# Seven products in place of eight for twenty row tiles of a gated MLP, with the later tables laid one stage later

## The edit

Row tiles 4 to 13 of gate and of up (20 in all) are taken two at a time. The two tiles, the two halves of the features and the two halves of the tokens make a 2 x 2 by 2 x 2 block product, which Strassen's scheme (in Winograd's form) makes from seven block products of six matmuls instead of eight. Four sums of the input blocks (T) are made once; four sums of the weight blocks (Q) are made by GpSimd for every pair of row tiles, and ScalarE and GpSimd split them into high and low parts. The sums of the products are made partly in PSUM, where a product is added onto another, and partly by VectorE. The buffers for this (QH, QL, TH, TL, Q, p1, u2, u3, G) lie where the octonion tables go, so these are now loaded only once the last hidden rows are made, 16 GU transfers ahead of each weight block of the down stage, and DN behind the last one. On the host the weight blocks are laid in another order.

```diff
+QUAD0 = 2
+PAIRS = 2 * (NJ // 2 - QUAD0)
+PAIR0 = IN_BLOCKS + 2 * QUAD0
...
+        QH = sb("QH", [P, 2, 2 * D], F32R, mlp)
+        QL = sb("QL", [P, 2, 2 * D], F32R, mlp)
+        TH = sb("TH", [P, 4, 2, SEQ], F32R, mlp)
+        TL = sb("TL", [P, 4, 2, SEQ], F32R, mlp)
+        Q = sb("Q", [P, 4, 2 * P], F32, mlp)
+        p1 = sb("p1", [P, 2, SEQ], F32, mlp)
+        u2 = sb("u2", [P, SEQ], F32, mlp)
+        u3 = sb("u3", [P, SEQ], F32, mlp)
+        G = sb("G", [P, 2, 2, SEQ], F32, mlp)
...
+        B11, B12 = (0, 2, 0), (0, 2, 1)
+        B21, B22 = (2, 4, 0), (2, 4, 1)
...
+            FIRST_DOWN = IN_BLOCKS + NJ
+            for n in range(IN_BLOCKS + 2, FIRST_DOWN + 2):
+                load_w(n)
+            sync.wait_ge(c12_ps, PAIRS)
+            sync.wait_ge(h_made, 3 * (PAIRS // 2))
+            sync.wait_ge(h11_made, PAIRS // 2)
...
-            loads = STREAM - IN_BLOCKS - 2
...
+            for g in range(OCT // 2):
+                for i in (2 * g, 2 * g + 1):
+                    for k in range(OCT):
+                        load_gu(i, k)
+                load_w(FIRST_DOWN + 2 + g)
+            load_w(STREAM - 1)
+            for m, i, lo, hi in hidden_rows():
+                for k in range(OCT):
+                    load_dn(m, i, lo, hi, k)
...
+            pool.wait_ge(lo2, TILES)
+            for kt in range(2, KT):
+                pool.tensor_tensor(hraw[:, 6 + kt, :], f(AH[:, kt, :]), f(AL[:, kt, :]), ALU.add
+                                   ).then_inc(x_high, 1)
+            pool.wait_ge(x_low, 2)
+            pool.wait_ge(x_high, 2)
+            pool.tensor_tensor(t_sum(2), x_sum(B22), x_sum(B12), ALU.subtract).then_inc(t3_made, 1)
+            split_w(IN_BLOCKS + 2)
+            split_w(IN_BLOCKS + 3)
...
+            def weight_sums(t, s):
+                w = wraw[:, pair_slot(s), :]
+                a11, a12, a22, a21 = (w[:, 2 * P * i:2 * P * (i + 1)] for i in range(4))
+                n = 2 * t + s + IN_BLOCKS
+                pool.wait_ge(w_in[pair_slot(s)], 16 * (t + w_loads(IN_BLOCKS + s)))
+                pool.wait_ge(q_lo, pair_of(t, s))
+                pool.tensor_tensor(Q[:, 0, :], a21, a22, ALU.add)
+                pool.tensor_tensor(Q[:, 2, :], a11, a21, ALU.subtract).then_inc(q_step, 1)
+                pool.wait_ge(q_step, 2 * pair_of(t, s) + 1)
+                pool.tensor_tensor(Q[:, 1, :], a22, Q[:, 2, :], ALU.subtract).then_inc(q_step, 1)
+                pool.wait_ge(q_step, 2 * pair_of(t, s) + 2)
+                pool.tensor_tensor(Q[:, 3, :], a12, Q[:, 1, :], ALU.subtract).then_inc(q_made, 1)
+            def pair_lo(t, s):
+                slot = pair_slot(s)
+                pool.wait_ge(q_hi, pair_of(t, s) + 1)
+                pool.tensor_tensor(QL[:, slot, :], Q[:, :, :].rearrange("p i n -> p (i n)"), f(QH[:, slot, :]),
+                                   ALU.subtract).then_inc(q_lo, 1)
+                pool.wait_ge(w_hi, 2 * t + s + IN_BLOCKS + 1)
+                pool.tensor_tensor(WL[:, slot, 0:6 * P], wraw[:, slot, 0:6 * P], f(WH[:, slot, 0:6 * P]),
+                                   ALU.subtract).then_inc(w_lo, 1)
+            weight_sums(QUAD0, 0)
+            pair_lo(QUAD0, 0)
+            weight_sums(QUAD0, 1)
+            with pool.Fori(QUAD0, NJ // 2 - 1) as t:
+                pair_lo(t, 1)
+                weight_sums(t + 1, 0)
+                pair_lo(t + 1, 0)
+                weight_sums(t + 1, 1)
+            pair_lo(NJ // 2 - 1, 1)
...
+            def q_hi_of(t, s, used):
+                slot = pair_slot(s)
+                act.wait_ge(q_made, pair_of(t, s) + 1)
+                if used is not None:
+                    act.wait_ge(c12_ps, used)
+                act.activation(QH[:, slot, :], Q[:, :, :].rearrange("p i n -> p (i n)"), ACT.Copy).then_inc(q_hi, 1)
+            def pair_w_hi(t, s, free, count):
+                slot = pair_slot(s)
+                act.wait_ge(w_in[slot], 16 * (t + w_loads(IN_BLOCKS + s)))
+                act.wait_ge(free, count)
+                act.activation(WH[:, slot, 0:6 * P], wraw[:, slot, 0:6 * P], ACT.Copy).then_inc(w_hi, 1)
+            def copy_p1(t, s):
+                act.wait_ge(p1_ps, pair_of(t, s) + 1)
+                act.activation(p1[:, s, :], ps[4 * s][:, :], ACT.Copy).then_inc(p1_copied, 1)
+            def pair_gates(t, opening):
+                quad = t - QUAD0
+                act.wait_ge(c11_ps, pair_of(t, 0) + 1)
+                if not opening:
+                    act.wait_ge(h11_made, quad)
+                act.activation(G[:, 0, 0, :], ps[0][:, :], ACT.Silu).then_inc(g11_act, 1)
+                for made, done, j, hf in ((c22_made, g22_act, 1, 1), (c21_made, g21_act, 1, 0), (c12_made, g12_act, 0, 1)):
+                    act.wait_ge(made, pair_of(t, 0) + 1)
+                    act.activation(G[:, j, hf, :], G[:, j, hf, :], ACT.Silu).then_inc(done, 1)
...
+            with act.Fori(QUAD0 + 1, NJ // 2 - 1) as t:
+                copy_p1(t, 0)
+                q_hi_of(t, 1, pair_of(t, 0))
+                pair_w_hi(t, 1, c12_ps, pair_of(t, 0))
+                pair_gates(t, False)
+                copy_p1(t, 1)
+                q_hi_of(t + 1, 0, pair_of(t, 1))
+                pair_w_hi(t + 1, 0, c12_ps, pair_of(t, 1))
...
+            def first_down_hi(e):
+                slot = (IN_BLOCKS + e) % 2
+                act.wait_ge(w_in[slot], 16 * w_loads(IN_BLOCKS + NJ + e))
+                act.wait_ge(c12_ps, PAIRS - 1 + e)
+                act.activation(WH[:, slot, :], wraw[:, slot, :], ACT.Copy).then_inc(w_hi, 1)
             t = NJ // 2 - 1
-            gate(t, 0)
-            gate(t, 1)
-            gate(t, 2)
-            next_w_hi(t, 0)
-            act.wait_ge(up_ps, 4 * t + 2)
+            copy_p1(t, 0)
+            q_hi_of(t, 1, pair_of(t, 0))
+            pair_w_hi(t, 1, c12_ps, pair_of(t, 0))
+            pair_gates(t, False)
+            copy_p1(t, 1)
+            first_down_hi(0)
+            act.wait_ge(x_low, 2)
             first_h_hi(0)
-            gate(t, 3)
-            act.wait_ge(up_ps, 4 * t + 4)
             first_h_hi(1)
-            next_w_hi(t, 1)
-            act.wait_ge(unit, 4 * t + 4)
+            first_down_hi(1)
+            act.wait_ge(h_made, 3 * (PAIRS // 2))
...
+            def product(bank, wh, wl, xh, xl, start):
+                for k in range(2):
+                    w = slice(k * P, (k + 1) * P)
+                    hH, lH, hL = (wh[:, w], xh[:, k, :]), (wh[:, w], xl[:, k, :]), (wl[:, w], xh[:, k, :])
+                    pe.matmul(bank[:, :], *hH, start=start and k == 0, stop=False, skip_group_check=True)
+                    pe.matmul(bank[:, :], *lH, start=False, stop=False, skip_group_check=True)
+                    mm = pe.matmul(bank[:, :], *hL, start=False, stop=k == 1, skip_group_check=True)
+                return mm
...
+            def pair_products(t, s, opening):
+                p, slot = pair_of(t, s), pair_slot(s)
+                A, B, C, E = (ps[4 * s + n] for n in range(4))
+                def w(i):
+                    return WH[:, slot, 2 * P * i:2 * P * (i + 1)], WL[:, slot, 2 * P * i:2 * P * (i + 1)]
+                def q(i):
+                    return QH[:, slot, 2 * P * i:2 * P * (i + 1)], QL[:, slot, 2 * P * i:2 * P * (i + 1)]
+                def x(part):
+                    return AH[:, part[0]:part[1], half(part[2])], AL[:, part[0]:part[1], half(part[2])]
+                def xt(i):
+                    return TH[:, i], TL[:, i]
+                pe.wait_ge(w_lo, 2 * t + s + IN_BLOCKS + 1)
+                pe.wait_ge(q_lo, p + 1)
+                if opening:
+                    pe.wait_ge(unit, 4 * t - 2 + 2 * s)
+                    pe.wait_ge(t_lo_pool, 2)
+                    pe.wait_ge(t_lo_dve, 2)
+                else:
+                    pe.wait_ge(c12_made, p - 1)
+                    if s == 0:
+                        pe.wait_ge(g11_act, t - QUAD0)
+                    else:
+                        pe.wait_ge(h11_made, t - QUAD0)
+                product(A, *w(0), *x(B11), True).then_inc(p1_ps, 1)
+                product(B, *q(1), *xt(1), True).then_inc(p6_ps, 1)
+                product(C, *q(0), *xt(0), True).then_inc(p5_ps, 1)
+                pe.wait_ge(u2_made, p + 1)
+                product(B, *q(2), *xt(2), False).then_inc(p7_ps, 1)
+                pe.wait_ge(p1_copied, p + 1)
+                product(A, *w(1), *x(B21), False).then_inc(c11_ps, 1)
+                product(E, *w(2), *xt(3), True).then_inc(p4_ps, 1)
+                pe.wait_ge(c22_made, p + 1)
+                product(C, *q(3), *x(B22), False).then_inc(c12_ps, 1)
+            for s in range(2):
+                pair_products(QUAD0, s, True)
+            with pe.Fori(QUAD0 + 1, NJ // 2) as t:
+                for s in range(2):
+                    pair_products(t, s, False)
...
+                pe.wait_ge(c12_made, PAIRS - 1 + hf)
+                pe.wait_ge((g11_act, h11_made)[hf], PAIRS // 2)
...
```

(200 more changed lines are left out.)

## What the kernel has to compute

```python
# layer 0: a mixer and a gated MLP
h = x + mamba2(rmsnorm(x, ln1_w), ...)
h2 = rmsnorm(h, ln2_w)
mlp = silu(h2 @ gate_w.T) * (h2 @ up_w.T) @ down_w.T      # gate_w, up_w: 1792 x 512
x = layernorm(x + h + mlp)
# an FFN with ternary octonion weights (the signed tables are built from w_gate, w_up, w_down)
gate = oct_ternary_linear(xp, w_gate); up = oct_ternary_linear(xp, w_up)
x = layernorm(x + oct_ternary_linear(silu(gate) * up, w_down))
```

## Baseline

| | before |
| --- | --- |
| median of three runs | 504.06 us (503.70 to 506.96) |
| the profiled execution's own time | 505.32 us |
| span of the profile | 503.3 us |
| TensorE busy | 488.8 us, 97% |
| VectorE busy | 222.4 us, 44% |
| GpSimd busy | 181.8 us, 36% |
| ScalarE busy | 156.5 us, 31% |
| granted TensorE clock, mean | 0.996 |
| chain that ended last, TensorE's share | 81% |

### Profiler output for the unedited kernel

The page is one execution under the profiler, slowest core; times in us unless marked ns, Lnnn a source line. Parts: engine busy times, 40 slices in busy tenths (PEclk is TensorE's granted clock), DMA queues, the critical chain, the costliest instruction groups (busy, mean ns, idle before and its releaser), DMA issues.

```text
span 503.3 us, 6048 instructions
## 1 busy us (share of the span) xinstructions
PE 488.8 (97%) x2229; PEld 395.3 (79%) x2229; DVE 222.4 (44%) x356; ACT 156.5 (31%) x251; POOL 181.8 (36%) x178
## 2 busy tenths in 40 slices
PE   8999999999899999999999999999999999999995
PEld 7878767676678888888888888888788888888884
DVE  3787997689871111111111154222776221212453
ACT  6558655233322221302212152222113433331000
POOL 4424789679640211303122131111223343433010
PEclk9989999999999999999999999999999999999999
DMA  8320243000003534223252324320000000000111
GB/s 294 129 77 9 66 158 116 0 1 1 1 0 115 147 82 129 72 74 90 67 151 59 106 69 126 102 86 10 1 1 0 1 0 1 0 1 1 64 42 63
DMA packets 32470, 31.63 MB, mean 63 GB/s; under 512 B 15552, under 2 KB 25792, under 8 KB 32448
## 3 DMA queue, kind: packets, MB, share of 16 engines
q1 hardware_dynamic: 32448, 31.34, 20.3%
HBM read 27.06 MB, written 4.26 MB: 62 GB/s over the span
## 4 chain that ended last, share of the span: by engine, by line
PE 81%; DVE 6%; issue 4%; POOL 4%; ACT 2%; DMA 1%; SPq 0%; POOLq 0%; DVEq 0%; ACTq 0%
PE ps L769 18%; PE ps L771 18%; PE ps L770 18%; PE ps L1044 8%; PE ps L1043 8%; PE ps L1075 3%; PE ps L1073 3%; DVE xn L1089 1%; POOL RH L421 1%; DVE yg L1243 1%; DMA xr<-x_rows 1%; PE ps L777 1%; POOL RL L423 1%; DVE AL L1316 1%; DVE S L1230 1%
## 5 line engine op out<-in xcount | busy, mean ns | idle before, releaser
L769 PE MATMUL ps<-AH,WH 128*128 128x512 f32 (+1 forms) x320 | 123.4, 386 | 0.5 <-DVE AL L297 0.5
L770 PE MATMUL ps<-AL,WH 128*128 128x512 f32 (+1 forms) x320 | 122.0, 381 | 0.0
L771 PE MATMUL ps<-AH,WL 128*128 128x512 f32 (+1 forms) x320 | 121.9, 381 | 0.0
L513 POOL TENSOR_TENSOR WL<-wraw,WH 128x1024 fp32r<-128x1024 f32 x18 | 43.2, 2400 | 150.9 <-ACT WH L688 117.9
L1288 DVE TENSOR_TENSOR hraw<-gbuf,ps 128x512 f32 (+1 forms) x28 | 19.3, 688 | 121.0 <-PE ps L771 121.0
L769 PEld LDWEIGHTS ps<-AH,WH 128*128 128x128 f32 x320 | 60.8, 190 | 13.0 <-issue 1.1
L770 PEld LDWEIGHTS ps<-AL,WH 128*128 128x128 f32 x320 | 60.7, 190 | 11.5 <-issue 0.2
L1043 PE MATMUL ps<-AH,GU 128*128 128x512 f32 (+1 forms) x184 | 69.7, 382 | 0.0
L771 PEld LDWEIGHTS ps<-AH,WL 128*128 128x128 f32 x320 | 60.7, 190 | 11.4
L1044 PE MATMUL ps<-AL,GU 128*128 128x512 f32 (+1 forms) x184 | 69.3, 380 | 0.0
L522 POOL TENSOR_TENSOR FL<-gbuf,FH 128x512 fp32r<-128x512 f32 x22 | 28.5, 1294 | 50.2 <-ACT FH L750 50.2
(11 more groups left out here) (148 smaller groups left out, 691.4 us busy)
## 6 DMA issues: line engine op xcount, KB each, us to landing
wraw<-w_stream SPq DMA_DIRECT2D x25, 512.0 KB, 3.7
GU<-gu_table SPq DMA_DIRECT2D x64, 88.0 KB, 3.3
out<-xr SPq DMA_DIRECT2D x8, 256.0 KB, 2.0
xr<-x_rows SPq DMA_DIRECT2D x3, 512.0 KB, 6.9
oraw<-oct_raw SPq DMA_DIRECT2D x1, 1056.0 KB, 10.0
wraw<-w_out SPq DMA_DIRECT2D x2, 512.0 KB, 3.5
DN<-dn_table SPq DMA_DIRECT2D x32, 32.0 KB, 2.0
gu_table<-tpos SPq DMA_DIRECT2D x2, 352.0 KB, 3.2
```

The source lines that it names most:

```text
L513: pool.tensor_tensor(WL[:, slot, :], wraw[:, slot, :], f(WH[:, slot, :]), ALU.subtract).then_inc(w_lo, 1)
L769: pe.matmul(out_ap, sH, mH, start=start, stop=False)
L770: pe.matmul(out_ap, sH, mL, start=False, stop=False)
L771: return pe.matmul(out_ap, sL, mH, start=False, stop=stop)
```

## Measured

Change in run time: -1.5%.

| | before | after |
| --- | --- | --- |
| median | 503.88 us (503.03 to 506.96, 4 runs) | 495.96 us (495.64 to 498.42, 4 runs) |
| ratio after to before, 95% interval | | 0.9848 (0.9823 to 0.9873) |
| span of the profile | 503.3 us | 494.0 us |
| TensorE matmuls, busy | 2229, 488.8 us | 2169, 473.8 us |
| VectorE busy | 222.4 us, 44% | 269.1 us, 54% |

The kernel is faster by 1.5% (1.3% to 1.8%), 7.9 us by the medians. Of the profile after, these are the lines that answer to those of before: first the stretch within the pairs (busy time by window, columns as in the earlier trace rows).

What follows compares the result with a forecast made beforehand. The prediction took TensorE as the limit where the change acts and summed 504.1 - 13.6 + 1.5 + 0.7 + 2 + 0.8 = 495.5 us, range 491 to 503.

Steps and rivals of the forecast that it cites:

- The gain, 60 x 0.227 = 13.6 us: In the pairs, where TensorE is the limit: five quads save 60 matmuls at 0.227 us each, 13.6 us less.
- the charge of 1.5 us: In the pairs: VectorE's gate products with both inputs in SBUF slow beside GpSimd, 0.3 us a quad, 1.5 us in all.
- The entry to the pairs, 0.7 us: At the start of the pairs: GpSimd has three long sums ahead of a weight split TensorE needs, 0.7 us lost.
- The entry to the down stage, 2 us: At the down stage: VectorE must finish its products before the first low parts, a stall of about 2 us.
- The down stage's weights behind the tables, 0.8 us: Down stage: table issues and weight block take 10.1 us against 10.9 us of matmuls; first block barely in time, 0.8 us.
- The way to slower: VectorE misses every pair's turn by 1.5 us, weight loads come 1 us late in five blocks: 514 us; chance of slower 0.09.

## Looking back

### Why the prediction was right, and which of its terms were off

The prediction said 495.5 us; it took 495.96. The mechanism held, and the cause is outright this: 60 matmuls fewer, 0.227 us each, on an engine that is never idle there gave back 13.6 us, and waits at the two ends of that stage and in the down stage behind it took 6.1 us away again. Three of the five terms were sized well, and two that were not cancelled in part (1.5 us charged where nothing came, 0.8 where 3.6 came), so that the total came within half a microsecond is in part luck.

**The gain, 60 x 0.227 = 13.6 us: right.** From a transposition early in the MLP to the first matmul of the down stage, the kernel went from 150.5 to 139.4 us, and 13.6 less the two waits at its ends (0.8 and 1.7 us, below) is 11.1. With one product of every pair made twice, so that 60 matmuls came back and all else stayed, this stretch took 153.0 us, 13.6 more.

**The pairs (two row tiles of gate or of up, both token halves, seven products) hold without a wait: the charge of 1.5 us was too much.** It was reckoned that VectorE, slowed by GpSimd, would have the next pair's first sum ready only half a microsecond before TensorE wants it, and 0.3 us were charged for that in each of five rounds. No wait came. VectorE's timeline at the turn from an up pair to the next gate pair, and GpSimd's beside it:

```profile
225.69 0.68 DVE L1572 TENSOR_TENSOR hraw<-u,ps 128x512 f32 x1
226.41 0.69 DVE L1555 TENSOR_TENSOR hraw<-hraw,G 128x512 f32 x1
228.36 0.69 DVE L1535 TENSOR_TENSOR u<-p,ps 128x512 f32<-128x512 f32 x1 [1.26 <-PE ps L1143]
...
223.18 1.26 POOL L582 TENSOR_TENSOR Q<-wraw 128x256 f32<-128x256 f32 x1
224.41 0.74 POOL L583 TENSOR_TENSOR Q<-wraw 128x256 f32<-128x256 f32 x1
...
228.94 2.40 POOL L592 TENSOR_TENSOR QL<-Q,QH 128x1024 fp32r<-128x1024 f32 x1 [1.25 <-ACT QH L804]
```

VectorE ends the old pair at 227.1 us and then stands idle for 1.26 us until TensorE has made the product it needs. TensorE has one more product (1.36 us) to do behind that one, so the margin is about 1.26 + 1.36 less the sum's own 0.69, 1.9 us rather than the half microsecond of the prediction. GpSimd too waits, for ScalarE's copy.

**The entry to the pairs, 0.7 us: right in size.** TensorE waits 0.56 us for GpSimd's weight split behind three long sums, and loses 0.8 us with the restart. By the lines below, the three sums alone would not have done it. VectorE was making a sum of input blocks from SBUF, and GpSimd's split, which started 1.1 us before that sum ended, took 3.37 us instead of its usual 2.40:

```profile
160.13 2.90 DVE L1511 TENSOR_TENSOR hraw<-hraw 128x1024 f32<-128x1024 f32 x1
...
161.91 3.37 POOL L442 TENSOR_TENSOR WL<-wraw,WH 128x1024 fp32r<-128x1024 f32 x1
```

By its usual time the split would have ended at 164.3 us, before TensorE wanted it (an estimate from these lines; no run shows it).

**The entry to the down stage, 2 us: right.** TensorE waits 1.44 us for VectorE's first low halves and loses 1.7 us.

**The down stage's weights behind the tables, 0.8 us: the step that was mis-sized; it measured 3.6 us.** The down stage went from 78.7 to 82.3 us, nearly all of it at one place (the queue that issues transfers, ScalarE, GpSimd, VectorE and TensorE, in order of time):

```profile
288.74 10.97 SPq L398 DMA_DIRECT2D GU<-gu_table  x16
299.75 0.59 SPq L347 DMA_DIRECT2D wraw<-w_stream  x1
...
304.51 1.06 ACT L887 ACTIVATE WH<-wraw 128x1024 fp32r<-128x1024 f32 x1 [13.79 <-DMA wraw<-w_stream]
305.48 1.99 ACT L877 ACTIVATE AH<-hraw 128x1024 fp32r x2
...
305.65 2.36 POOL L611 TENSOR_TENSOR WL<-wraw,WH 128x1024 fp32r<-128x1024 f32 x1 [18.85 <-ACT WH L887]
...
306.66 3.57 DVE L1591 TENSOR_TENSOR AL<-hraw,AH 128x1024 fp32r<-128x1024 f32 x2 [14.50 <-ACT AH L877]
...
309.15 0.50 PE L922 MATMUL ps<-WH,AH 128*128 128x512 f32 x1 [3.05 <-DVE AL L1591]
```

The prediction had set the issues of one group (16 x 0.607 + 0.35 = 10.1 us) against the matmuls of one block (10.9 us). When the first issue starts, how long the block takes to land and what its splits cost stand in no term of that sum. TensorE was through with the second block at about 306 us, and the third one's way up to it was longer at three places. The 16 issues took 10.97 us and not 9.7, since each has 0.04 us between it and the next and one of them took 1.19 us. The block landed 4.7 us after its issue began (of which the issue itself was 0.59), where 3.7 had been usual in the kernel before. And the low half that TensorE needed, which has nothing to do with the weights, ended 1.1 us after GpSimd's split (308.0 us): ScalarE copies the hidden rows only behind the weight block, so VectorE started 1.0 us into that split and was held up by it. This is the first of VectorE's two low halves by itself:

```profile
306.66 2.43 DVE L1591 TENSOR_TENSOR AL<-hraw,AH 128x1024 fp32r<-128x1024 f32 x1 [14.50 <-ACT AH L877]
```

By its usual 1.2 us it would have ended with the split. The three make 1.3 + 1.0 + 1.1 = 3.4 us, about what TensorE lost there (3.05 us of waiting and a slow restart). But VectorE, the releaser by name, was not the cause of the whole wait: with each weight block issued one group of tables earlier, the third one ahead of all of them, the same low halves were held up as long (2.48 us) and came in time, and the down stage took 78.7 us again (493.4 us in all).

It is an interaction, not the place of the tables alone. With the tables moved in the same way but all eight products kept, the down stage took only 79.1 us: there the transfers start 1.0 us after the stage's first matmul, in the changed kernel 4.6 us after it (288.74 against 284.09), since VectorE makes four low halves and a sum ahead of the last hidden rows. Of these 4.6 us some 2.2 are again one low half that started inside a split by GpSimd, and took 2.88 us instead of 0.69:

```profile
284.46 2.88 DVE L1586 TENSOR_TENSOR AL<-hraw,AH 128x512 fp32r<-128x512 f32 x1
...
283.88 2.92 POOL L611 TENSOR_TENSOR WL<-wraw,WH 128x1024 fp32r<-128x1024 f32 x1 [5.32 <-ACT WH L861]
```

The prediction knew this price, 2.48 us instead of 0.68, from this very turn of the kernel before, and charged it in the pairs, where VectorE's products took 0.86 us at most, and not here. With the last rows made ahead of half of the low halves, the hold fell on the last product (2.24 us instead of 0.69); the transfers started 1.6 us earlier and the stage shrank by 1.5 us.

The sum with the measured terms: -13.6 + 0.8 + 1.7 + 3.6 = -7.5 us, against 7.9 by the medians. The prediction had charged 5.0 us where 6.1 came. **The way to slower**, VectorE and GpSimd late in every pair, did not happen in any part: there was no wait between 180 and 275 us. GpSimd was busier than the three quarters that the prediction reckoned (20.7 of 25 us), but its work comes a pair ahead.

### What to carry to other kernels

Taking matmuls out of a stage in which TensorE never waits gives back their full pace, and the price is to be sought at the stage's two ends and in whatever had to make room for the new buffers. Where bulk transfers are moved into a later stage, follow the first small transfer behind them through issue, landing, copy and split up to the matmul, and include what the copying engine does in between, and whether VectorE and GpSimd will both be reading SBUF just there. Here, issuing each weight block one group of tables earlier gave back 3.5 us of the stage. Read a wait's releaser as the last link of a chain, and ask what that link itself waited for.

### What the runs showed of the hardware

The contention between VectorE and GpSimd, when VectorE has both inputs in SBUF, goes both ways. The prediction had it as a cost of VectorE's alone (2.48 us instead of 0.68). In the pairs it is mostly GpSimd that pays; at the down stage, as shown above, it is mostly VectorE. For the pairs (min, median and max ns of one instruction, of GpSimd and of VectorE, changed kernel):

```profile
L582 POOL TENSOR_TENSOR Q<-wraw x10: 733/742/1267, 174.8 to 261.3; 128x256 f32<-128x256 f32 x10
...
L1555 DVE TENSOR_TENSOR hraw<-hraw,G x15: 691/692/857, 203.9 to 288.0; 128x512 f32 x9, 128x512 f32<-128x512 f32 x6
```

The weight sum of GpSimd at 223.18 us (1.26 us, in the timeline of the turn from an up pair to a gate pair) started just after this product of VectorE's:

```profile
223.16 0.69 DVE L1555 TENSOR_TENSOR hraw<-hraw,G 128x512 f32 x1
```

The sum took 1.26 us in place of 0.74, the product its usual 0.69 us. In the kernel whose last product was moved ahead, GpSimd was first (284.14 us), and VectorE's product took 2.24 us. In all the overlaps of this kind between 150 and 350 us of the changed kernel, the one that started second ended after the other. VectorE's sums with one input in PSUM kept 0.67 to 0.69 us throughout. By the Trainium skill ("SBUF — State Buffer", section "Who interferes with whom") a VectorE instruction with two SBUF inputs contends with a GpSimd instruction that reads SBUF, one with at most one SBUF input (outside VectorE's two-port modes) does not, and issue order decides who blocks; the trace agrees on all three, with the numbers just given.

A transfer's issue is longer in a stream of transfers: the 512 KB weight block took 0.33 us to issue with nothing ahead of it (at 271.18 us) and 0.59 us behind 16 table transfers. The four blocks behind 16 transfers each landed 3.7 to 4.7 us after their issue began, those between 165 and 272 us, with no table traffic, after 3.1 to 3.4 us.
